# Second stage: loads of h and of the composites issued from ScalarE's queue

## The chip, the cores and the metric

One Trainium2 chip, eight cores, each with one image of the batch of eight. The time of a run is in microseconds of the slowest core; the figure for a kernel is the median of its runs.

## The reference, cut to what matters

```python
# x: (8, 64, 256, 256); C = 256 channels; P = 8
x = conv1x1(x, w_in) + b_in                      # 64 -> 256 channels
xp = patches of 8 x 8
x = irfft2(rfft2(xp) * fft_filter)               # a filter of its own for each channel
x = depthwise_conv7x7(x, w_dw) + b_dw
x = gelu(x, approximate=False)
x = conv1x1(x, w_out) + b_out                    # 256 -> 64 channels
```

## The kernel before

Each core works through its image in three parts, all in float32 split into a high and a low part for TensorE.

The **first stage** makes the first 1x1 convolution and stores its result in DRAM as `h_dram`, in 64 groups of four channels (960 KB a group). Beside it TensorE multiplies the filter of each channel with its 7x7 taps into one *composite* per channel, stored as `e_dram` (196 KB a group).

The **second stage**, `composites_applied_then_conv_out`, applies them, channel by channel. It has three buffers for h (`H_SLOTS`) and three for the raw composites `eraw` (`E_SLOTS`), two for the gelu result `g`, and four of PSUM (`BUFS`). Group k is made of the channels 4k to 4k+3:

- SyncE issues all transfers from one program and into one queue. It loads the first groups, and then for each k: `load_h(k + 2)`, `load_e(k + 3)`, `store_g(k)`. `load_h` waits until VectorE has used up the buffer's former group (`h_lo`), `load_e` until its former composites are used (`e_lo`). `store_g` waits after each gelu of the group (L523, one small transfer for each into the SBUF tile `direct`), and then issues five stores of the whole group (L528).
- ScalarE: for each channel c it makes a quarter of the high parts of the composites of group k + 2 (`composite_hi`, L662: it waits for `e_loaded`), and then gelu of channel c (L683), which waits for the matmuls of its pair of channels (`mm_done`). At the first channel of a group (`j == 0`) it also waits until the stores out of that buffer of g have landed (`g_stored`, `direct_put`).
- VectorE: for each channel it adds the bias to h (L759, `h_hi`), makes a quarter of the low parts of the composites of group k + 1 (L732, `e_lo`), and the low part of h (L767, `h_lo`). It runs up to four channels ahead of TensorE (`V_SLOTS`), which `mm_done` gates.
- TensorE: 72 matmuls (L600) for each pair of channels, after `h_lo` and `e_lo` of the pair and after the gelus of the pair two before it.
- GpSimd copies one row of each group into h (`put_last`), also after `h_lo`.

The **third part** loads the gelu results back and makes the second 1x1 convolution (L643); SyncE issues its loads and stores.

Of the kernel before, what the change touches and what calls it, by code (L numbers as in the profile page):

```python
# [36 lines left out]
GRP = 4  # L37
BANK = 512
DMA = 16
# [3 lines left out]
def real(ap):  # L43

    return ap.bitcast(F32R)


def wait(eng, sem, count):

    if count > 0:  # L50
        eng.wait_ge(sem, count)
# [347 lines left out]
def composites_applied_then_conv_out(nc, sems, b_in_r, b_dw_r, e_dram, h_dram, h_last, w_out_t, b_out_c, g_dram, y):  # L399
# [6 lines left out]


    GROUPS, _, STORED, _, BX = h_dram.shape
    BY = STORED + 1
    C, D = w_out_t.shape  # L410
# [17 lines left out]
    E_SLOTS = 3  # L428
    V_SLOTS = 4
    H_SLOTS = 3  # L430
# [22 lines left out]
    with ExitStack() as ctx:  # L453
# [9 lines left out]
        eraw = n.sbuf("eraw", [128, E_SLOTS, SPREAD, GRP, SPREAD])  # L463
        ehi = n.sbuf("ehi", [128, E_SLOTS, 2, GRP, E_ROWS, BLK_X])
        elo = n.sbuf("elo", [128, E_SLOTS, 2, GRP, E_ROWS, BLK_X])
        h = n.sbuf("h", [128, H_SLOTS, BY, GRP, BX])
# [9 lines left out]
        e_loaded = [n.sem(f"e_loaded{i}") for i in range(E_SLOTS)]  # L476
        h_loaded, h_put = [n.sem(f"h_loaded{i}") for i in range(H_SLOTS)], n.sem("h_put")
        zero = n.sem("zero")
        h_hi, h_lo = n.sem("h_hi"), n.sem("h_lo")
        e_hi, e_lo = n.sem("e_hi"), n.sem("e_lo")  # L480
# [17 lines left out]
        def window(q):  # L498

            c0 = 1 if q % BLK_X < HALO else 0  # L500
            if q < DIRECT:
                return direct[:, :, q, :, c0:c0 + BX]
            i, l = divmod(q - DIRECT, LOAD)
            return graw[:, i % SLOTS, :, l, :, c0:c0 + BX]

        @block.sync
        def _(sp):
            def load_e(k):
                wait(sp, e_lo, 4 * (k - E_SLOTS + 1))
                sp.dma_start(eraw[64:128, k % E_SLOTS].rearrange("p r c x -> p (r c x)"), e_dram[k]  # L510
                             ).then_inc(e_loaded[k % E_SLOTS], DMA)

            def load_h(k):
                wait(sp, h_lo, GRP * (k - H_SLOTS + 1))
                sp.dma_start(h[:, k % H_SLOTS, 0:STORED].rearrange("p y j b -> p (y j b)"),  # L515
                             h_dram[k].rearrange("p y j b -> p (y j b)")).then_inc(h_loaded[k % H_SLOTS], DMA)

            def store_g(k):
                for j in range(GRP):

                    sp.wait_ge(g_done, k * GRP + j + 1)
                    f, c = divmod(k * GRP + j, 128)
                    sp.dma_start(direct[c:c + 1, f].rearrange("o l t c -> o l (t c)"),  # L523
                                 g[FIRST_DIRECT[j % 2]:FIRST_DIRECT[j % 2] + DIRECT, k % 2, j, 0:BY].rearrange("l t c -> l (t c)")
                                 ).then_inc(direct_put[k % 2], DMA)

                for parity, parts, px, t0 in G_STORES:
                    sp.dma_start(g_dram[k * GRP:(k + 1) * GRP, px, :].rearrange("(i o) p t -> o p i t", o=2)[parity],  # L528
                                 g[parts, k % 2, parity::2, t0:t0 + BY].rearrange("p i t c -> p i (t c)")
                                 ).then_inc(g_stored[k % 2], DMA)  # L530

            def load_g(i):

                wait(sp, y_done, DIRECT + (i - SLOTS + 1) * LOAD if i >= SLOTS else 0)
                px = (DIRECT + i * LOAD + FIRST_PX) % PX
                if i == LOADS - 1:
                    for l in range(LOAD):
                        for f in range(KH):
                            sp.dma_start(graw[:, i % SLOTS, f, l].rearrange("p t c -> p (t c)"),
                                         g_dram[f * 128:(f + 1) * 128, px + l, :]).then_inc(last_loaded[l], DMA)  # L540
                    return
                for f in range(KH):
                    sp.dma_start(graw[:, i % SLOTS, f].rearrange("p l t c -> p l (t c)"),
                                 g_dram[f * 128:(f + 1) * 128, px:px + LOAD, :]).then_inc(gelu_loaded[i % SLOTS], DMA)

            def store_y(r):

                for done in y_out:
                    sp.wait_ge(done, (r + 1) * BLK_X // 2)
                sp.dma_start(y.rearrange("d (t s) w -> d t s w", s=BLK_Y)[:, :, r, :], yb[r % 2 * D:(r % 2 + 1) * D]  # L550
                             ).then_inc(y_stored[r % 2], DMA)

            load_h(0)
            load_e(0)
            for t, src in ((b_in, b_in_r), (b_dw, b_dw_r)):
                sp.dma_start(t[:], src.to_broadcast([128, C])).then_inc(b_loaded, DMA)
            load_e(1)
            load_h(1)
            load_e(2)
            sp.dma_start(w[:], w_out_t.rearrange("(f p) d -> p f d", p=128)).then_inc(w_loaded, DMA)  # L560
            sp.dma_start(bias[:], b_out_c).then_inc(w_loaded, DMA)
            for k in range(GROUPS):
                if k + H_SLOTS - 1 < GROUPS:
                    load_h(k + H_SLOTS - 1)
                if k + E_SLOTS < GROUPS:
                    load_e(k + E_SLOTS)
                store_g(k)

            for sem in g_stored:
                sp.wait_ge(sem, G_DMAS * DMA * GROUPS // 2)  # L570
            for sem in direct_put:
                sp.wait_ge(sem, GRP * DMA * GROUPS // 2)

            for i in range(EARLY):
                load_g(i)
            for r in range(BLK_Y):

                for q in range(r * BLK_X, (r + 1) * BLK_X, LOAD):
                    i = (q - DIRECT) // LOAD + SLOTS
                    if EARLY <= i < LOADS:  # L580
                        load_g(i)
                store_y(r)
            for sem in y_stored:
                sp.wait_ge(sem, DMA * BLK_Y // 2)
# [70 lines left out]

        @block.scalar
        def _(act):
            def composite_hi(k, d, half):
                act.wait_ge(e_loaded[k % E_SLOTS], DMA * (k // E_SLOTS + 1))
                wait(act, mm_done, (k - E_SLOTS + 1) * GRP)  # L660
                comp = eraw[64:128, k % E_SLOTS, :, :, REACH[d]].rearrange("p r c x -> p c r x")
                act.copy(real(ehi[64 * half:64 * half + 64, k % E_SLOTS, d, :,  # L662
                                  PATCH * half:PATCH * half + SPREAD, 0:comp.shape[3]]), comp).then_inc(e_hi, 1)

            AHEAD = E_SLOTS - 1

            act.wait_ge(zero, 14)
            for k in range(AHEAD):
                for part in range(4):
                    composite_hi(k, part % 2, 1 - part // 2)  # L670
            act.wait_ge(b_loaded, 2 * DMA)
            for c in range(C):
                k, j = divmod(c, GRP)
                if k + AHEAD < GROUPS:
                    composite_hi(k + AHEAD, j % 2, 1 - j // 2)
                if j == 0:

                    wait(act, g_stored[k % 2], G_DMAS * DMA * (k // 2))
                    wait(act, direct_put[k % 2], GRP * DMA * (k // 2))


                act.wait_ge(mm_done, c + 2 - c % 2)
                act.activation(g[:, k % 2, j],  # L683
                               ps[:, c % BUFS, AT[c % 2]:AT[c % 2] + TY * TROW].rearrange("p (t c) -> p t c", c=TROW)[:, :, 0:TX],
                               ACT.Gelu, bias=b_dw[:, c:c + 1]).then_inc(g_done, 1)

            act.wait_ge(w_loaded, 2 * DMA)
            for q in range(STEPS + LAG):
                if q < STEPS:

                    if q < DIRECT:
                        for sem in direct_put:
                            act.wait_ge(sem, GRP * DMA * GROUPS // 2)
                    elif q >= STEPS - LOAD:
                        act.wait_ge(last_loaded[q % LOAD], DMA * KH)
                    else:
                        i = (q - DIRECT) // LOAD
                        act.wait_ge(gelu_loaded[i % SLOTS], DMA * KH * (i // SLOTS + 1))
                    wait(act, y_done, q - HI_SLOTS + 1)
                    act.copy(real(ghi[:, q % HI_SLOTS]), window(q)).then_inc(g_hi, 1)  # L700
                if q >= LAG and (q - LAG) % 2 == 0:
                    src, dst = put_y(act, q - LAG)
                    act.activation(dst, src, ACT.Identity, bias=bias[:, 0:1]).then_inc(y_out[0], 1)  # L703
# [148 lines left out]
```

## Time and profile before

| | |
|---|---|
| median of 3 runs | 1398.76 us (1388.18 to 1400.52) |
| profiled execution, its own time | 1381.39 us |
| its span, slowest core (core 5) | 1379.6 us |
| spans of the eight cores | 1363.3 to 1379.6 us |
| second stage, first to last matmul, core 5 | 405.58 to 1108.52 us of the span |

The profile is of one execution, on its slowest core. The rows below come from the page of that profile and from questions to its trace. PE is TensorE's matmul, DVE VectorE, ACT ScalarE, SPq the program of SyncE, in which the issue of a transfer takes time; a name such as sp_eraw is the tile `eraw` of the second stage. "A <- B" is "A waited for B". PEclk is the clock that TensorE was granted, as a share of 2.4 GHz.

### The profile page before, as it was taken

The numbers are of one execution on the slowest core, as the hardware profiler recorded it, in microseconds if no ns is written. First come the engines' busy times: TensorE is split into PE (matmuls) and PEld (weight loads), VectorE is DVE, ScalarE is ACT, GpSimd is POOL, SyncE is SP. The second block draws the span as 40 slices with busy tenths as digits, with TensorE's granted clock in tenths as the row PEclk, the third lists the DMA queues.
The fourth block names the chain that finished last, engine by engine and source line by source line (L and its number), as shares of the span: only waits on it lengthen the run. The fifth ranks groups of instructions, "written<-read, shape, count | busy, mean of one in ns | idle before, by whom it ended". The sixth has DMA issues, their size and how long they took to land.

```text
span 1379.6 us, 31439 instructions; the slowest of 8 cores (1363.3 to 1379.6 us)
## 1 busy us (share of the span) xinstructions
PE 1167.4 (85%) x13072; PEld 1045.9 (76%) x13072; DVE 931.3 (68%) x1283; ACT 738.2 (54%) x1006; POOL 23.0 (2%) x73
## 2 busy tenths in 40 slices
PE   3988899899939899989988998989888978877776
PEld 3988898899939899889888998988888943333333
DVE  4757675667646666666666666655666659988887
ACT  2646555566524444454444444434445368877776
POOL 0000000000010000000000000000000000000000
PEclk9989999999969999999999999999999999999999
DMA  8499999999876878888778777786877679999994
GB/s 178 123 259 290 249 300 266 244 264 291 248 193 168 223 207 216 213 210 223 200 200 200 200 212 204 204 220 174 221 209 204 173 254 315 328 328 328 318 327 101
DMA packets 249332, 320.24 MB, mean 232 GB/s; under 512 B 15116, under 2 KB 195942, under 8 KB 242150
## 3 DMA queue, kind: packets, MB, share of 16 engines
q1 hardware_dynamic: 249190, 318.22, 84.0%
q8 instruction: 104, 1.70, 0.6%
q14 instruction: 38, 0.31, 0.1%
HBM read 156.42 MB, written 153.09 MB: 224 GB/s over the span
## 4 chain that ended last, share of the span: by engine, by line
DMA 25%; PE 14%; DVE 10%; SPq 8%; ACT 7%; issue 7%; ACTq 0%; POOL 0%; DVEq 0%
DMA sp_eraw<-composites 22%; PE out_ps L600 10%; SPq L528 6%; PE out_ps L643 4%; DVE h_last L780 3%; DVE out_graw L777 3%; ACT sp_g L683 3%; ACT sp_ehi L662 2%; ACT out_ghi L700 2%; DVE sp_lo L767 1%; DMA y<-h_last 1%; DVE sp_elo L732 1%; SPq L515 1%; SPq L523 1%; DVE out_direct L777 1%
## 5 line engine op out<-in xcount | busy, mean ns | idle before, releaser
L600 PE MATMUL out_ps<-sp_hi,sp_ehi 64*128 64x272 f32 (+9 forms) x3072 | 474.8, 302 | 90.1 <-DVE sp_lo L767 89.9
L600 PE MATMUL out_ps<-sp_lo,sp_ehi 64*128 64x272 f32 (+9 forms) x3072 | 469.6, 299 | 0.0
L600 PE MATMUL out_ps<-sp_hi,sp_elo 64*128 64x272 f32 (+9 forms) x3072 | 468.3, 298 | 0.0
L600 PEld LDWEIGHTS out_ps<-sp_hi,sp_ehi 64*128 64x128 f32 (+1 forms) x3072 | 308.0, 183 | 99.6 <-DVE sp_lo L767 75.8
L662 ACT CAST sp_ehi<-sp_eraw 64x448 fp32r<-64x448 f32 (+1 forms) x256 | 135.4, 530 | 345.6 <-DMA sp_eraw<-composites 341.0
L600 PEld LDWEIGHTS out_ps<-sp_hi,sp_elo 64*128 64x128 f32 (+1 forms) x3072 | 308.8, 184 | 0.0
L600 PEld LDWEIGHTS out_ps<-sp_lo,sp_ehi 64*128 64x128 f32 (+1 forms) x3072 | 308.8, 184 | 0.0
L759 DVE TENSOR_SCALAR sp_hi<-sp_h,sp_b_in 128x512 fp32r<-128x512 f32 x256 | 124.1, 485 | 162.1 <-DMA sp_h<-hidden 105.0
L643 PE MATMUL out_ps<-out_ghi,out_w_parts 128*64 128x512 f32 x512 | 167.1, 408 | 61.2 <-DVE out_graw L777 49.2
L683 ACT ACTIVATE sp_g<-out_ps,sp_b_dw 128x561 f32<-128x561 f32 x256 | 186.4, 730 | 58.4 <-PE out_ps L600 52.9
L732 DVE TENSOR_TENSOR sp_elo<-sp_eraw,sp_ehi 64x448 fp32r<-64x448 f32 (+1 forms) x256 | 144.1, 563 | 90.2 <-ACT sp_ehi L662 85.6
L767 DVE SCALAR_TENSOR_TENSOR sp_lo<-sp_h,sp_b_in,sp_hi 128x512 fp32r<-128x512 f32 x256 | 192.9, 754 | 8.3
L238 PE MATMUL in_psx<-in_w_hi,in_xsplit 128*128 128x256 f32 x512 | 143.3, 308 | 39.1 <-DVE in_xsplit L354 16.5
L643 PEld LDWEIGHTS out_ps<-out_ghi,out_w_parts 128*64 128x64 f32 x512 | 62.4, 137 | 139.8 <-DVE out_graw L777 92.0
L777 DVE TENSOR_TENSOR out_graw<-out_graw,out_ghi 128x1024 fp32r<-128x1024 f32 x112 | 136.3, 1227 | 25.2 <-ACT out_ghi L700 23.9
L238 PEld LDWEIGHTS in_psx<-in_w_hi,in_xsplit 128*128 128x128 f32 x512 | 102.0, 199 | 43.5 <-issue 26.2
L239 PE MATMUL in_psx<-in_w_lo,in_xsplit 128*128 128x256 f32 x512 | 134.2, 291 | 0.0
L700 ACT CAST out_ghi<-out_graw 128x1024 fp32r<-128x1024 f32 x112 | 112.9, 1057 | 0.7
L703 ACT ACTIVATE h_last<-out_ps,out_bias 64x512 f32<-64x512 f32 x64 | 82.3, 1285 | 53.4 <-PE out_ps L643 33.8
L239 PEld LDWEIGHTS in_psx<-in_w_lo,in_xsplit 128*128 128x128 f32 x512 | 102.4, 200 | 0.0
L265 PE MATMUL in_tp<-in_wdw_mov,in_tap_tab 128*128 128x192 f32 (+2 forms) x784 | 100.0, 281 | 0.2 <-DVE in_shifted L294 0.2
L265 PEld LDWEIGHTS in_tp<-in_wdw_mov,in_tap_tab 128*128 128x128 f32 x784 | 96.8, 200 | 0.6 <-issue 0.4
(55 smaller groups left out, 1093.1 us busy)
## 6 DMA issues: line engine op xcount, KB each, us to landing
sp_h<-hidden SPq DMA_DIRECT2D x64, 960.0 KB, 10.2
out_graw<-gelu SPq DMA_DIRECT2D x54, 1056.0 KB, 13.1
hidden<-in_h_first SPq DMA_DIRECT2D x64, 512.0 KB, 5.8
hidden<-h_last SPq DMA_DIRECT2D x56, 512.0 KB, 6.5
gelu<-sp_g SPq DMA_DIRECT2D x64, 363.0 KB
gelu<-sp_g SPq DMA_DIRECT2D x64, 330.0 KB
in_xs<-x SPq DMA_DIRECT2D x32, 512.0 KB, 8.6
y<-h_last SPq DMA_DIRECT2D x16, 1024.0 KB, 15.1
```

What stands on the lines that cost most here:

```text
L238: pe.matmul(out, lhs, real(whi[:, :]), start=True, stop=False)
L239: mm = pe.matmul(out, lhs, real(wlo[:, :]), start=False, stop=True)
L265: mm = pe.matmul(tp[a % 2][:, at // BANK, at % BANK:at % BANK + wide], real(tap_tab[:, (X * 2 * ROWS + t) * 2 * PATCH:][:, 0:128]), real(w ...
L600: return pe.matmul(bank[0:rows * BLK_X, r0 + down - t0:r1 + down - t0, 0:cols], real(weights[:, at * BLK_X:(at + rows) * BLK_X]), real(v[p ...
L643: mm = pe.matmul(y_ps[0:D, q % NB].rearrange("p (t c) -> p t c", c=BX), real(w_parts[:, f, a]), real(v[:, f]), start=i == 0, stop=i == len ...
L662: act.copy(real(ehi[64 * half:64 * half + 64, k % E_SLOTS, d, :, PATCH * half:PATCH * half + SPREAD, 0:comp.shape[3]]), comp).then_inc(e_h ...
L683: act.activation(g[:, k % 2, j], ps[:, c % BUFS, AT[c % 2]:AT[c % 2] + TY * TROW].rearrange("p (t c) -> p t c", c=TROW)[:, :, 0:TX], ACT.G ...
L700: act.copy(real(ghi[:, q % HI_SLOTS]), window(q)).then_inc(g_hi, 1)
L732: dve.tensor_tensor(real(elo[64 * half:64 * half + 64, k % E_SLOTS, d, :, PATCH * half:PATCH * half + SPREAD, 0:cols]), comp, ehi[64:128, ...
L759: dve.tensor_scalar(real(big), src, in_bias, None, ALU.add).then_inc(h_hi, 1)
L767: dve.scalar_tensor_tensor(real(rest), src, in_bias, big, ALU.add, ALU.subtract).then_inc(h_lo, 1)
L777: dve.tensor_tensor(real(window(q)), window(q), ghi[:, q % HI_SLOTS], ALU.subtract).then_inc(g_lo, 1)
```

## The change

SyncE keeps the stores of the second stage, the biases and the weights. The functions `load_h` and `load_e` move into ScalarE's program. ScalarE issues the first six loads ahead of its first cast: h of groups 0 to 2, composites of 0 to 2. Later it issues at the first channel of each group k, after that channel's `composite_hi` and ahead of the gelu's waits: `load_h(k + 3)`, which waits for `h_lo` up to the last channel of group k, and `load_e(k + 4)`, which waits for `e_lo` of group k + 1 (at k = 0 also `load_e(3)`). Buffers and semaphores are the same.

```diff
@@ SyncE
-            def load_e(k):
-            def load_h(k):
...
-            load_h(0)
-            load_e(0)
             for t, src in ((b_in, b_in_r), (b_dw, b_dw_r)):
                 sp.dma_start(t[:], src.to_broadcast([128, C])).then_inc(b_loaded, DMA)
-            load_e(1)
-            load_h(1)
-            load_e(2)
...
             for k in range(GROUPS):
-                if k + H_SLOTS - 1 < GROUPS:
-                    load_h(k + H_SLOTS - 1)
-                if k + E_SLOTS < GROUPS:
-                    load_e(k + E_SLOTS)
                 store_g(k)
@@ ScalarE
+            def load_e(k):
+                wait(act, e_lo, 4 * (k - E_SLOTS + 1))
+                act.dma_start(eraw[64:128, k % E_SLOTS].rearrange("p r c x -> p (r c x)"), e_dram[k]
+                             ).then_inc(e_loaded[k % E_SLOTS], DMA)
+
+            def load_h(k):
+                wait(act, h_lo, GRP * (k - H_SLOTS + 1))
+                act.dma_start(h[:, k % H_SLOTS, 0:STORED].rearrange("p y j b -> p (y j b)"),
+                             h_dram[k].rearrange("p y j b -> p (y j b)")).then_inc(h_loaded[k % H_SLOTS], DMA)
+
+            load_h(0)
+            load_e(0)
+            load_e(1)
+            load_h(1)
+            load_e(2)
+            load_h(2)
...
                 if k + AHEAD < GROUPS:
                     composite_hi(k + AHEAD, j % 2, 1 - j // 2)
                 if j == 0:
+                    if k + H_SLOTS < GROUPS:
+                        load_h(k + H_SLOTS)
+                    if k == 0:
+                        load_e(E_SLOTS)
+                    if k + E_SLOTS + 1 < GROUPS:
+                        load_e(k + E_SLOTS + 1)
 
                     wait(act, g_stored[k % 2], G_DMAS * DMA * (k // 2))
```

## Rows read from the trace of the kernel before

**Rows 1.** The page, part 4: the chain that ended last.

```profile
DMA 25%; PE 14%; DVE 10%; SPq 8%; ACT 7%; issue 7%; ACTq 0%; POOL 0%; DVEq 0%
DMA sp_eraw<-composites 22%; PE out_ps L600 10%; SPq L528 6%; PE out_ps L643 4%; DVE h_last L780 3%; DVE out_graw L777 3%; ACT sp_g L683 3%; ACT sp_ehi L662 2%; ACT out_ghi L700 2%; DVE sp_lo L767 1%; DMA y<-h_last 1%; DVE sp_elo L732 1%; SPq L515 1%; SPq L523 1%; DVE out_direct L777 1%
```

**Rows 2.** Waits, core 5: who waited for whom, us in total, times, longest us.

```profile
ACT sp_ehi L662 <- DMA sp_eraw<-composites: 341.0, 63, 14.2
DVE sp_hi L759 <- DMA sp_h<-hidden: 105.0, 43, 5.1
...
PE out_ps L600 <- DVE sp_lo L767: 89.9, 46, 23.5
...
ACT sp_g L683 <- PE out_ps L600: 52.9, 34, 5.2
```

**Rows 3.** The chain in order of time: start us, us, what.

```profile
940.05 11.93 DMA sp_eraw<-composites
...
955.80 9.73 PE out_ps L600 x140
...
970.15 0.50 SPq L523
...
972.34 2.09 SPq L528
...
974.93 0.44 SPq L515
...
975.42 10.66 DMA sp_eraw<-composites
```

**Rows 4.** Timeline of ScalarE without stalls: start us, us, line, operation, idle before.

```profile
417.25 0.73 ACT L683 ACTIVATE sp_g<-out_ps,sp_b_dw 128x561 f32<-128x561 f32 x1 [2.10 <-PE out_ps L600]
...
418.51 0.73 ACT L683 ACTIVATE sp_g<-out_ps,sp_b_dw 128x561 f32<-128x561 f32 x1
...
421.95 0.73 ACT L683 ACTIVATE sp_g<-out_ps,sp_b_dw 128x561 f32<-128x561 f32 x1 [2.11 <-PE out_ps L600]
```

**Rows 5.** Windows: busy of PE, PEld, DVE, ACT, POOL, then PEclk, DMA share, GB/s.

```profile
405.58:1108.52 702.94, 636.30 (x9216) 626.70 (x9216) 441.12 (x760) 317.78 (x504) 17.60 (x61) 0.97 0.77 202
405.58:412.50 6.92, 6.92 (x76) 6.92 (x78) 3.33 (x6) 1.71 (x2) 0.29 (x1) 0.66 0.29 99
500.00:600.00 100.00, 89.62 (x1334) 87.66 (x1332) 66.09 (x114) 49.32 (x79) 2.60 (x9) 1.00 0.83 219
933.40:938.40 5.00, 5.00 (x46) 5.00 (x48) 3.33 (x6) 1.47 (x4) 0.29 (x1) 0.50 0.49 113
946.00:951.00 5.00, 5.00 (x80) 5.00 (x78) 3.07 (x6) 1.49 (x3) 0.29 (x1) 1.00 0.45 78
1130.00:1320.00 190.00, 147.43 (x568) 71.19 (x566) 167.62 (x143) 149.84 (x142) 0.00 (x0) 0.99 1.00 322
```

**Rows 6.** Timeline of TensorE, first matmul after a wait (idle in brackets).

```profile
933.36 0.60 PE L600 MATMUL out_ps<-sp_hi,sp_ehi 64*128 64x272 f32 x2 [3.59 <-DVE sp_lo L767]
```

**Rows 7.** Source lines 515 and 510: issue ns min/median/max, and time to landing.

```profile
L515 SPq DMA_DIRECT2D sp_h<-hidden x64: 319/452/2081, 389.0 to 1085.5; - x64
...
DMA to landing us min/median/max: 7.3/10.2/13.1
...
L510 SPq DMA_DIRECT2D sp_eraw<-composites x64: 457/840/2091, 389.3 to 1074.9; - x64
...
DMA to landing us min/median/max: 6.6/10.5/12.9
```

**Rows 8.** Timeline of SyncE: its five stores of gelu in one group.

```profile
935.34 4.17 SPq L528 DMA_DIRECT2D gelu<-sp_g  x5
```

**Rows 9.** Timeline of VectorE, channels 4k+2 and 4k+3: first and last piece.

```profile
945.55 0.49 DVE L759 TENSOR_SCALAR sp_hi<-sp_h,sp_b_in 128x512 fp32r<-128x512 f32 x1 [0.95 <-PE out_ps L600]
...
949.19 0.76 DVE L767 SCALAR_TENSOR_TENSOR sp_lo<-sp_h,sp_b_in,sp_hi 128x512 fp32r<-128x512 f32 x1
```

More of the change, by code:

```diff
@@ L507, in _ @@
         def _(sp):
-            def load_e(k):
-                wait(sp, e_lo, 4 * (k - E_SLOTS + 1))
-                sp.dma_start(eraw[64:128, k % E_SLOTS].rearrange("p r c x -> p (r c x)"), e_dram[k]
-                             ).then_inc(e_loaded[k % E_SLOTS], DMA)
-            def load_h(k):
-                wait(sp, h_lo, GRP * (k - H_SLOTS + 1))
-                sp.dma_start(h[:, k % H_SLOTS, 0:STORED].rearrange("p y j b -> p (y j b)"),
-                             h_dram[k].rearrange("p y j b -> p (y j b)")).then_inc(h_loaded[k % H_SLOTS], DMA)
             def store_g(k):
```

## Prediction

> **What bounds the kernel now.** Start with the chain that ended last [rows 1]. Its largest piece is no engine: 22% of the span is one kind of transfer, the 196 KB loads of the composites into eraw, all of them in the second stage. Next, the table of waits [rows 2]: ScalarE stands 341.0 us in 63 waits for these loads ahead of its casts (L662), VectorE 105.0 us in 43 for the loads of h, and TensorE 89.9 us in 46 for what VectorE makes from both. The gelu (L683) waits for matmuls alone, never for a store. The order of a wait is read from the chain, piece by piece [rows 3]: load of the composites 11.93 us, casts, VectorE's subtractions, 9.73 us of matmuls, gelus, SyncE's five stores of gelu (one alone takes 2.09 us to issue), the issue of the h load 0.44 us, then the next load of composites, 10.66 us. So the loop closes through SyncE's program: load_e(k+3) stands behind store_g(k-1), which waits for the last gelu of its group; ScalarE needs the load one group later, and holds the next gelus back until it has landed.
>
> How much of the stage is TensorE's own work? Where nothing is late, two gelus that each wait for a pair of channels stand 4.70 us apart (417.25 and 421.95) [rows 4]. The stage has 128 pairs, and its matmuls (9216 = 128 x 72, so no record is missing) fill 702.94 us at a mean granted clock of 0.97 [rows 5]. Per group of four channels that is 702.94 / 64 = 10.98 us, against 2 x 4.70 = 9.41 us without stalls. The first pair runs from 405.58 to about 412.50 with the clock at 0.66, after the change of stage: 6.92 - 4.70 = 2.22 us that stay. Floor of the stage: 128 x 4.70 + 2.2 = 604 us, so 99 us lie between now and the floor. Of that, 89.9 less the 23.5 us ahead of the first matmul (its longest wait) = 66 us are waits, and most of the rest is the clock, which stands at its lower level (1.2 GHz, a share of 0.50) for a while after some of them, as from 933.4 to 938.4 us after one of 3.6 us [rows 5, 6]: 0.03 x 703 = 21 us.
>
> **The change, part by part.** *Removed from SyncE:* 64 issues of h and 64 of e, median 0.45 and 0.84 us [rows 7], 1.29 us a group, with their waits on h_lo and e_lo. SyncE then does stores only: five gelu stores in 4.17 us [rows 8] and four direct ones at about 0.5 us [rows 3], 6.2 us of a group of 9.4, and no store waits for more than gelu. POOL's put_last waits for h_lo itself and passes no moved step.
>
> *Moved in time:* the composites of k+4 are asked for where k+3 were, and h of k+3 where k+2 was, one group (9.4 us) more ahead. At the stall-free pace the e load goes out about 5.7 us after the pair that ends group k-1 (next part), and its cast comes two groups and 2 us after that pair: 18.8 + 2.0 - 5.7 = 15.1 us for a landing of 10.5 us median, 12.9 at most [rows 7]. The h load has 5 x 4.70 - 4.9 = 18.6 us for 10.2, 13.1 at most. So both are in time with 2 us left even at their slowest, as long as they land no later than now. That takes off the 66 us of waits, and with them most of the 21 us of clock, together with the small delays in between: 99 us at the best end.
>
> *Added to ScalarE:* at channel 4k, after its cast, a wait for h_lo of channel 4k+3, two issues, and a wait for e_lo that is met by then (VectorE makes that composite ahead of the last h_lo). Queued behind it: gelu(4k), which TensorE needs two pairs later (PSUM has four buffers) and which SyncE's stores need. Its price, step by step: in a stretch without stall VectorE starts on the pair 4k+2 with the matmuls' end at 945.55 and ends its last h_lo at 949.19 + 0.76 = 949.95 [rows 9], 4.40 us later; two issues at the medians end at 951.24; gelu(4k) could have started at 945.55 + 4.70 = 950.25, so it is 1.0 us late. gelu, cast, gelu take 419.24 - 417.25 = 1.99 us [rows 4]: done at 953.23. TensorE asks for them at 945.55 + 9.41 = 954.96. The added wait is hidden with 1.7 us left; once the two issues take over 1.29 + 1.73 = 3.0 us, each further us is a us of the group. Their longest are 2.08 and 2.09 us [rows 7]; how long ScalarE takes to issue a DMA no row shows, as all issues are SyncE's. Bounds: nothing, and 4.17 - 3.02 = 1.15 us a group (74 us). I take nothing, nearest to the median rows of the same two DMAs.
>
> *The first issues:* six loads in ScalarE's queue ahead of its first cast, some 3 us of issue in time in which it waits anyway (its first cast waits for its load); the biases no longer stand behind h(0) and e(0). Bounds -2 to +2 us; I take 0.
>
> **What the transfers allow.** The stage moves 202 GB/s x 702.94 us / 64 = 2.22 MB a group [rows 5], and at the floor's 9.44 us that is 235 GB/s. The highest mean in a long stretch of the stage is 219 GB/s, at a DMA share of 0.83; at that rate a group takes 2.22 / 0.219 = 10.1 us, the stage 649 us. On the other hand the engines idle while a load is awaited (946 to 951 us: share 0.45, 78 GB/s), and run at 322 GB/s in the third stage. So the stage should end between 604 and 649 us. I take the middle, 627 us: both engines and transfers would then be at over 90% of what they have shown, where some waits must come back. The gain is 703 - 627 = 76 us; 6 us of it I leave to ScalarE's issues that overlap SyncE's stores (0.1 us a group, an estimate between nothing and 1.15): **70 us**. Nothing else of the program is touched. Profiled execution: 1381.4 - 70 = 1311 us (its span 1379.6 to 1310). The median of the runs lies 17 us above that execution; I take off the same 70 us: **1329 us**.
>
> **Against this stands a rule** of the Trainium skill (DMA: Bandwidth & Descriptors, Issuing engines are not separate DMA queues): DMAs from several engines run on the same 16 DMA engines and interleave, and a second issuer saves only issue time. No run here shows two issuers yet. By it the time would follow rival B, and the forecast agrees with it in one thing, that it counts on no faster transfer, only on an earlier one.
>
> **The rivals.** *B, the transfers set the pace as they do now.* If loads and stores in flight together deliver no more than the stage's 202 GB/s, each load lands later by what it was asked for earlier; the group stays at 2.22 / 0.202 = 11.0 us: 1399 us, no change. For it: the landings of 10 us for an h load whose 983 kB take 3.1 us at the 322 GB/s of the third stage, so they queue already [rows 5, 7]. Against: the idle stretch above. Half-way cases (210 to 219 GB/s) give 1372 to 1345.
>
> *C, slower: ScalarE's issue queues behind SyncE's.* The loads are issued about 4.4 to 5.7 us after a pair's end, and SyncE is at its five stores just then. If the two issuers share one generator in order, an issue waits for the rest of the stores, up to 4.17 us: two issues 1.29 + 4.17 = 5.46, over the point of 3.0 by 2.4 us, a group of 9.4 + 2.4 = 11.9 us: 64 x 0.9 = 58 us slower than now, 1457 us, more where a wait brings the clock down. It turns slower than now from issues of 4.6 us a group. For it: single stores that take SyncE 2.09 us to issue [rows 3]. Against: the longest of h or e is half of what is needed.
>
> *D, the loads go out no earlier than now*, because ScalarE itself arrives late at channel 4k, or its wait for h_lo is long: it would still be a group ahead by number, so this costs only part of the gain; 1365 to 1399 us.
>
> **How the numbers follow.** Forecast (1300 to 1357 us, the floor of 604 and the transfers' 649 with the issues' upper end in part): 0.72. B 0.12, two thirds of it half-way. C 0.07. D 0.09, half of it under 1385. A measurement of this kernel tells about 1%, 14 us, from no change. Faster by over 1%: 0.72 + 0.08 + 0.04 = 0.84; within: 0.09; slower: 0.07. The range for 8 in 10 goes from the floor, 1398.8 - 99 = 1300, to 1374, which takes in the half-way cases of B.
>
> **What would show it.** Right: ScalarE's wait for eraw falls from 341 us to under 60, VectorE's for h under 40, TensorE's for sp_lo under 40 (23 of them ahead of the stage); matmuls of the stage in 610 to 645 us, clock 0.99; the rate in the stage up to 220 to 235 GB/s; landings of e and h as long as now or longer; chain through TensorE. New: ScalarE waiting about 1 us a group for sp_lo. Wrong: B if the rate stays near 202 and the waits for eraw stay; C if gelu stands behind issues on ScalarE of over 3 us a group and TensorE waits for g_done; and a gelu that waits for a store of g, of which there is none now, would show that the loads hold the stores up: a cost that I put at nothing, since the five are issued 0.5 + 4.17 = 4.7 us after the group's last gelu, and their buffer is written again 9.41 + 4.70 - 1.99 = 12.1 us after it, which leaves 7.4 us, and 1.7 us more before TensorE waits. No row shows when a store lands; at the 13.1 us of the slowest h load it would cost 4.0 us a group.

## The result, and the profile after

The changed kernel is faster: 1334.3 us against 1395.3 (medians of 4 runs each), ratio 0.956 with a 95% interval of 0.950 to 0.962. One run of the changed kernel, and one each of E4 and E5 below, were slowed by a lower clock on one half of the cores; ratios and the medians of the table below leave them out. The forecast was 1329 us. Its profiled execution spans 1333.4 us against 1379.6.

The chain that ended last in the profile after, shares of the span, the answer to [rows 1]:

```profile
PE 23%; DMA 21%; DVE 9%; issue 6%; SPq 5%; ACT 5%; ACTq 1%; DVEq 0%
PE out_ps L581 20%; DMA gelu<-sp_g 14%; DMA y<-h_last 5%; SPq L518 5%; PE out_ps L624 3%; DVE h_last L784 3%; DVE out_graw L781 3%; ACT sp_g L687 2%; ACT sp_ehi L660 2%; ACT out_ghi L704 2%; DVE sp_elo L736 1%; DVE sp_lo L771 1%; DMA sp_b_dw<-b_dw_r 1%; DVE out_direct L781 1%; SPq L513 1%
```

Loads of the composites are out of it. TensorE's matmuls of the second stage now lead with 20%, and a new transfer follows: 14% for gelu<-sp_g, the **stores** of gelu (L518), which no gelu waited for before. The waits tell the same (who waited for whom, us in total, times, longest), beside [rows 2]; the numbers of lines have moved: L687 is the gelu, L660 the cast, L581 the matmul, L736 and L771 the low parts of the composites and of h:

```profile
ACT sp_g L687 <- DMA gelu<-sp_g: 167.2, 33, 6.8
...
ACT sp_g L687 <- DVE sp_elo L736: 68.0, 17, 4.5
...
PE out_ps L581 <- DVE sp_lo L771: 50.5, 29, 25.2
...
ACT sp_g L687 <- DVE sp_lo L771: 42.2, 9, 5.2
ACT sp_g L687 <- PE out_ps L581: 36.1, 31, 3.4
...
ACT sp_ehi L660 <- DMA sp_eraw<-composites: 21.3, 2, 18.3
```

ScalarE's wait for composites fell from 341.0 to 21.3 us, both times at the start of the stage, and VectorE's 105.0 us for h are gone. But gelu waits 167.2 us for its stores. Its 110.2 us for VectorE (68.0 and 42.2) take in the issues of the two loads that stand ahead of it: in the group shown under E2, the low part of h that load_h waits for ends at 893.53, the two issues end at 895.46, and gelu starts at 895.59. The profile names sp_elo there, since a piece of it ended last, at 895.42; but the load of the composites had been issued at 893.93 and had not waited for that piece.

The chain in order of time shows how such a wait closes the loop (start us, us, what), where [rows 3] showed the loads:

```profile
875.00 11.49 DMA gelu<-sp_g
...
886.51 0.02 ACT sp_g L687
...
889.13 9.73 PE out_ps L581 x141
...
900.90 0.50 SPq L513
...
903.08 1.33 SPq L518
...
904.45 13.49 DMA gelu<-sp_g
```

Here the stores of a group land 11.49 and 13.49 us after the start of the last of their five issues, and the gelu two groups on, which writes the same buffer of g, stands and waits. The whole stage, from its first matmul to the end of its last one (window, busy time of PE, PEld, DVE, ACT and POOL, then PEclk, DMA share, GB/s), answers to the first of [rows 5]:

```profile
411.76:1058.57 646.81, 619.10 (x9216) 611.12 (x9216) 442.58 (x760) 318.20 (x503) 17.59 (x61) 0.99 0.77 220
```

646.8 us against 702.9: 56.1 us less, at a clock of 0.99 instead of 0.97. The span shrank by 46.2 only. The stage begins 6.2 us later, 4.5 of that because the first stage, which is the same in both, ended later in this execution (GpSimd's wait for its start is 392.2 us instead of 387.7), 1.7 between the issue of the first load and the first matmul; and what follows the stage took 3.7 us more. -56.1 + 6.2 + 3.7 = -46.2.

How long ScalarE takes to issue the two loads, and when they land, by source line, beside [rows 7]:

```profile
L646 ACTq DMA_DIRECT2D sp_h<-hidden x64: 321/327/1067, 393.4 to 1024.5; - x64
...
DMA to landing us min/median/max: 6.1/10.6/16.6
...
L641 ACTq DMA_DIRECT2D sp_eraw<-composites x64: 453/1514/2876, 393.9 to 1014.8; - x64
...
DMA to landing us min/median/max: 6.8/11.3/15.6
```

### The profile page after: what moved, and what is told of

The parts are those of the page before. It is cut to its first block, busy times and chain, and to the rows that moved or that the text cites. A ratio compares the mean times of both kernels' runs of the same rounds, so it can differ in the third digit from the quotient of the medians.

```text
span 1333.4 us, 31439 instructions; the slowest of 8 cores (1314.9 to 1333.4 us)
## 1 busy us (share of the span) xinstructions
PE 1154.4 (87%) x13072; PEld 1032.4 (77%) x13072; DVE 931.9 (70%) x1283; ACT 737.7 (55%) x1006; POOL 23.0 (2%) x73
## 4 chain that ended last, share of the span: by engine, by line
PE 23%; DMA 21%; DVE 9%; issue 6%; SPq 5%; ACT 5%; ACTq 1%; DVEq 0%
PE out_ps L581 20%; DMA gelu<-sp_g 14%; DMA y<-h_last 5%; SPq L518 5%; PE out_ps L624 3%; DVE h_last L784 3%; DVE out_graw L781 3%; ACT sp_g L687 2%; ACT sp_ehi L660 2%; ACT out_ghi L704 2%; DVE sp_elo L736 1%; DVE sp_lo L771 1%; DMA sp_b_dw<-b_dw_r 1%; DVE out_direct L781 1%; SPq L513 1%
## 5 line engine op out<-in xcount | busy, mean ns | idle before, releaser
L581 PE MATMUL out_ps<-sp_hi,sp_ehi 64*128 64x272 f32 (+8 forms) x3072 | 468.8, 297 | 50.7 <-DVE sp_lo L771 50.5
L581 PE MATMUL out_ps<-sp_lo,sp_ehi 64*128 64x272 f32 (+8 forms) x3072 | 464.4, 294 | 2.2 <-issue 2.2
L581 PE MATMUL out_ps<-sp_hi,sp_elo 64*128 64x272 f32 (+8 forms) x3072 | 463.0, 293 | 0.0
L687 ACT ACTIVATE sp_g<-out_ps,sp_b_dw 128x561 f32<-128x561 f32 x256 | 186.5, 730 | 318.3 <-DMA gelu<-sp_g 167.2
L581 PEld LDWEIGHTS out_ps<-sp_hi,sp_ehi 64*128 64x128 f32 (+1 forms) x3072 | 301.2, 178 | 58.5 <-DVE sp_lo L771 32.5
L581 PEld LDWEIGHTS out_ps<-sp_lo,sp_ehi 64*128 64x128 f32 (+1 forms) x3072 | 302.4, 178 | 2.4 <-issue 2.4
L581 PEld LDWEIGHTS out_ps<-sp_hi,sp_elo 64*128 64x128 f32 (+1 forms) x3072 | 302.4, 178 | 0.0
L736 DVE TENSOR_TENSOR sp_elo<-sp_eraw,sp_ehi 64x448 fp32r<-64x448 f32 (+1 forms) x256 | 144.1, 564 | 128.9 <-ACT sp_ehi L660 124.7
L771 DVE SCALAR_TENSOR_TENSOR sp_lo<-sp_h,sp_b_in,sp_hi 128x512 fp32r<-128x512 f32 x256 | 192.9, 754 | 8.3
L238 PE MATMUL in_psx<-in_w_hi,in_xsplit 128*128 128x256 f32 x512 | 144.1, 309 | 42.2 <-DVE in_xsplit L354 17.2
L660 ACT CAST sp_ehi<-sp_eraw 64x448 fp32r<-64x448 f32 (+1 forms) x256 | 135.6, 531 | 27.4 <-DMA sp_eraw<-composites 21.3
## 6 DMA issues: line engine op xcount, KB each, us to landing
sp_h<-hidden ACTq DMA_DIRECT2D x64, 960.0 KB, 10.6
```

The costliest lines, as they stand in the source:

```text
L238: pe.matmul(out, lhs, real(whi[:, :]), start=True, stop=False)
L581: return pe.matmul(bank[0:rows * BLK_X, r0 + down - t0:r1 + down - t0, 0:cols], real(weights[:, at * BLK_X:(at + rows) * BLK_X]), real(v[p ...
L687: act.activation(g[:, k % 2, j], ps[:, c % BUFS, AT[c % 2]:AT[c % 2] + TY * TROW].rearrange("p (t c) -> p t c", c=TROW)[:, :, 0:TX], ACT.G ...
L736: dve.tensor_tensor(real(elo[64 * half:64 * half + 64, k % E_SLOTS, d, :, PATCH * half:PATCH * half + SPREAD, 0:cols]), comp, ehi[64:128, ...
L771: dve.scalar_tensor_tensor(real(rest), src, in_bias, big, ALU.add, ALU.subtract).then_inc(h_lo, 1)
```

## The experiments

So two questions were open. Which part of the change gave the gain: that loads are asked for a group earlier, or that they have a queue of their own? And why does the stage stay some 40 us above its floor, at which the forecast's best end put it? Every kernel was run beside the kernel before on the same chip: E1 to E4 on one chip, where before took 1389.0 us, E5 to E8 on another, with 1386.6. The ratios are to these, so kernels are compared by ratio. The stage is measured on the profiled slowest core; the next column has its shortest and longest time among the eight cores of the same execution. The last column counts, of 60 loads of h (the first four left out), those issued while SyncE was issuing the five stores of a group.

| kernel | median us | ratio to before (95%) | stage us | eight cores us | gelu's wait for stores us | h loads among stores |
|---|---|---|---|---|---|---|
| before (profiled execution) | 1395.3 | | 702.9 | 684 to 705 | none | 0 |
| changed | 1334.3 | 0.956 (0.950 to 0.962) | 646.8 | 632 to 649 | 167.2 | 60 |
| E1 one queue, asked for a group earlier | 1301.3 | 0.937 (0.930 to 0.943) | 611.2 | 610 to 612 | 25.7 | 0 |
| E2 ScalarE's queue, order as before | 1298.4 | 0.936 (0.931 to 0.941) | 608.8 | 609 to 610 | 2.3 | 0 |
| E3 changed, loads at third channel | 1346.1 | 0.971 (0.965 to 0.977) | 661.4 | 643 to 662 | 174.2 | 34 |
| E4 changed, three buffers of g | 1316.8 | 0.949 (0.943 to 0.955) | 613.1 | 610 to 613 | none | 60 |
| E5 changed, loads at fourth channel | 1299.5 | 0.937 (0.934 to 0.940) | 615.2 | 610 to 617 | none | 0 |
| E6 changed, composites alone | 1296.2 | 0.935 (0.932 to 0.938) | 610.9 | 609 to 613 | 10.2 | 0 |
| E7 changed, h alone | 1320.6 | 0.952 (0.949 to 0.956) | 627.7 | 621 to 628 | 140.5 | 60 |
| E8 before, loads ahead of stores | 1296.6 | 0.934 (0.931 to 0.938) | 616.3 | 612 to 616 | 191.8 | 0 |

The diffs below leave out the first loads, ahead of the loops, which move with the later ones.

**E1, one queue, one group earlier.** The loads go back to SyncE, in the changed kernel's order:

```diff
             for k in range(GROUPS):
-                if k + H_SLOTS - 1 < GROUPS:
-                    load_h(k + H_SLOTS - 1)
-                if k + E_SLOTS < GROUPS:
-                    load_e(k + E_SLOTS)
+                if k + H_SLOTS < GROUPS:
+                    load_h(k + H_SLOTS)
+                if k == 0:
+                    load_e(E_SLOTS)
+                if k + E_SLOTS + 1 < GROUPS:
+                    load_e(k + E_SLOTS + 1)
                 store_g(k)
```

Expected:

> All transfers stay in SyncE's one queue, but its loads are asked for one group earlier, in the order of the changed kernel (h of k+3 and composites of k+4 ahead of the stores of group k). Theory 1 (the gain is the earlier request): most of it is here, 1320 to 1350 us, ScalarE's wait for eraw under 60 us; the stores of gelu, alone in front of the loads, land in time, so that gelu waits little for them. Theory 2 (the gain is the second queue, in which loads do not stand behind stores): no gain, over 1380 us, waits for eraw near 340 us.

Measured: 1301 us, and the stage at its floor, 611.2 us at a clock of 1.00:

```profile
413.74:1024.89 611.15, 610.96 (x9216) 609.66 (x9216) 445.00 (x760) 318.69 (x503) 17.63 (x61) 1.00 0.87 232
```

TensorE is busy for all but 0.2 us of it. Theory 1 holds and theory 2 falls: a second queue is not needed. It is more than theory 1 had asked for: the ratio, 0.937, lies clear of the changed kernel's 0.956.

**E2, ScalarE's queue, nothing further ahead.**

```diff
                 if j == 0:
-                    if k + H_SLOTS < GROUPS:
-                        load_h(k + H_SLOTS)
-                    if k == 0:
-                        load_e(E_SLOTS)
-                    if k + E_SLOTS + 1 < GROUPS:
-                        load_e(k + E_SLOTS + 1)
+                    if k + H_SLOTS - 1 < GROUPS:
+                        load_h(k + H_SLOTS - 1)
+                    if k + E_SLOTS < GROUPS:
+                        load_e(k + E_SLOTS)
```

Expected:

> ScalarE issues the loads in its own queue, but no further ahead than SyncE did (at channel 4k: h of k+2, composites of k+3). Theory 1: the composites are asked for some 9 us before their cast at the stall-free pace and land after about 11, so most of the waits for eraw are back: 1365 us or more. Theory 2: as fast as the changed kernel, 1325 to 1340 us.

Measured: 1298 us, with no stall at all in the stage:

```profile
411.34:1020.12 608.78, 608.76 (x9216) 608.42 (x9216) 445.08 (x760) 316.87 (x502) 17.63 (x61) 1.00 0.82 235
```

So theory 1, as I had put it, falls too: a group more of look-ahead is not needed either. Theory 2, which gave 1325 to 1340 us, missed as well. Each half of the change by itself reaches the floor, and both together do not. What differs is the moment of the issue; E5 tests it. ScalarE's queue (ACTq) and SyncE's (SPq) in E2, from the timelines (start us, us, what):

```profile
887.34 0.73 ACT L684 ACTIVATE sp_g<-out_ps,sp_b_dw 128x561 f32<-128x561 f32 x1 [2.10 <-PE out_ps L581]
887.64 0.33 ACTq L646 DMA_DIRECT2D sp_h<-hidden  x1
...
890.09 4.66 SPq L518 DMA_DIRECT2D gelu<-sp_g  x5
```

The loads of E2 wait for nothing new, so ScalarE's program, which runs ahead of its datapath, issues them at 887.64, in the middle of the gelus of the group before, 2.45 us ahead of the five stores. All 60 loads of h come ahead of the stores like this one. Composites asked for there land after 8.7 us (median), in time. In the changed kernel the wait for h_lo of the *last* channel of the group moves the same two issues among the stores:

```profile
892.78 0.75 DVE L771 SCALAR_TENSOR_TENSOR sp_lo<-sp_h,sp_b_in,sp_hi 128x512 fp32r<-128x512 f32 x1
...
891.70 4.15 SPq L518 DMA_DIRECT2D gelu<-sp_g  x5
...
893.56 0.33 ACTq L646 DMA_DIRECT2D sp_h<-hidden  x1
893.93 1.53 ACTq L641 DMA_DIRECT2D sp_eraw<-composites  x1
...
895.59 0.73 ACT L687 ACTIVATE sp_g<-out_ps,sp_b_dw 128x561 f32<-128x561 f32 x1 [3.86 <-DVE sp_elo L736]
```

**E3, loads at the third channel.** The waits of the loads themselves have then long been met.

```diff
-                if j == 0:
+                if j == 2:
                     if k + H_SLOTS < GROUPS:
                         load_h(k + H_SLOTS)
...
                         load_e(k + E_SLOTS + 1)
+                if j == 0:
```

Expected:

> The changed kernel with the loads issued at the third channel of each group instead of the first, about 2.5 us later at the stall-free pace: after the stores of the group before are issued and before the next ones, and after h_lo has long come. Theory A (what is left above the floor are stores of gelu that share the DMA engines with the loads issued in the same moments): gelu's wait for stores falls from 167 us to under 70, second stage from 647 to 612 to 632 us, in all 1305 to 1322 us. Theory B (what is left is ScalarE's added wait for VectorE, 110 us, and its issues): the waits for VectorE vanish, those for stores stay at 150 us or more, and the stage gets shorter too, by up to 15 us. Theory C (the DMA engines are simply full): stage within 5 us of 647, waits for stores stay.

Measured: 1346 us; the stage 661.4 us, gelu's wait for stores 174.2 us, that for VectorE gone. None of the three theories gave this: it got slower. The moment of issue was only in part the one that I had worked out, behind the stores. In 34 of 60 groups the loads went out among the five stores, as at 892.95, while SyncE issued its five from 890.17 to 894.69. In the other 26 they went out behind the last store, and in each of these the gelu that stands ahead of them in ScalarE's program had itself waited for stores, as at 884.99:

```profile
884.99 0.73 ACT L689 ACTIVATE sp_g<-out_ps,sp_b_dw 128x561 f32<-128x561 f32 x1 [6.24 <-DMA gelu<-sp_g]
885.19 0.33 ACTq L646 DMA_DIRECT2D sp_h<-hidden  x1
...
890.17 4.52 SPq L518 DMA_DIRECT2D gelu<-sp_g  x5
...
892.95 0.33 ACTq L646 DMA_DIRECT2D sp_h<-hidden  x1
```

So E3 does not test theory A, whose loads were to go out behind the stores. Of theory B it shows that ScalarE's added wait for VectorE, 110 us in the changed kernel, disappeared and the stage got no shorter; that this wait is hidden, E4 shows. Why E3 is slower than the changed kernel no run takes apart.

**E4, three buffers of g**, with 8 columns instead of 16 taking the direct way, to make room.

```diff
+    G_SLOTS = 3
...
-    DIRECT = 16
+    DIRECT = 8
...
-                    wait(act, g_stored[k % 2], G_DMAS * DMA * (k // 2))
-                    wait(act, direct_put[k % 2], GRP * DMA * (k // 2))
+                    wait(act, g_stored[k % G_SLOTS], G_DMAS * DMA * (k // G_SLOTS))
+                    wait(act, direct_put[k % G_SLOTS], GRP * DMA * (k // G_SLOTS))
```

Expected:

> The changed kernel with a third buffer for g, so that a store of gelu has one group more to land; to make room in SBUF, 8 instead of 16 columns go the direct way, so two more groups of columns are loaded back in the third part (1 MB each, up to some 8 us there; its second stage stores 66 KB a group more to DRAM and less into SBUF). Theory A: gelu's wait for stores is gone, second stage 612 to 625 us. Theory B: the stage stays at 640 to 650 us, ScalarE waits for VectorE instead. Theory C: the stage stays near 640 us and other transfers (h, composites) are waited for instead.

Measured: the stage at 613.1 us, as theory A has it, though the loads go out among the stores as in the changed kernel, and ScalarE still waits 85 us for VectorE and stands 74 us more ahead of a gelu where the profile shows nothing that it waited for:

```profile
ACT sp_g L688 <- PE out_ps L582: 117.3, 79, 4.1
...
ACT sp_g L688 <- DVE sp_elo L737: 85.0, 24, 3.9
ACT sp_g L688 <- issue: 74.2, 23, 3.3
```

These are hidden: without the wait for stores the stage is 34 us shorter, on the eight cores' medians 28 us (638.9 to 610.8). The edit also halves the columns that go the direct way, and no run has that alone. The gain in time is smaller, 1317 us with an interval that overlaps that of the changed kernel: the third part now loads more, and what follows the stage takes 289.2 us instead of 274.8.

**E5, loads at the fourth channel**, a moment like that of E2, with the changed kernel's loads.

```diff
-                if j == 0:
+                if j == 3:
                     if k + H_SLOTS < GROUPS:
                         load_h(k + H_SLOTS)
...
+                if j == 0:
```

Expected:

> The changed kernel with the loads at the fourth channel of each group. ScalarE's program passes a load's issue as soon as the gelu ahead of it has its matmuls, so they go out some 0.3 us after the pair that ends the group, 2 to 2.5 us ahead of the first of its five stores; the buffers that they ask for are the same. Theory P (what the change loses is the moment: loads in ScalarE's queue that are issued while SyncE's stores are under way let these land late): waits of gelu for stores under 20 us, second stage 609 to 616 us, 1293 to 1308 us in all. Theory Q (it is the depth: loads a group further ahead take the DMA engines from the stores wherever they are put): stage 635 us or more, 1325 us or more.

Measured: 1300 us, stage 615.2 us, no wait for stores. Theory P: with the same loads, queue and depth, the moment alone takes the loss back. On its timelines the loads go out at 885.23, 2.56 us ahead of the five stores at 887.79:

```profile
885.23 0.33 ACTq L646 DMA_DIRECT2D sp_h<-hidden  x1
...
887.79 3.78 SPq L518 DMA_DIRECT2D gelu<-sp_g  x5
```

**E6, the composites alone on ScalarE**, at the changed kernel's place; h from SyncE.

```diff
             for k in range(GROUPS):
+                if k + H_SLOTS < GROUPS:
+                    load_h(k + H_SLOTS)
                 store_g(k)
...
                 if j == 0:
-                    if k + H_SLOTS < GROUPS:
-                        load_h(k + H_SLOTS)
```

Expected:

> The composites (196 KB a group) are loaded from ScalarE's queue at the changed kernel's place; h (960 KB) from SyncE's queue, one group further ahead than before, right behind the stores of the group before. Theory P: the little that overtakes the stores costs little: stage 609 to 620 us, gelu waits for stores under 60 us, 1293 to 1315 us. Theory R (it is the issue of two loads on ScalarE, 1.8 us, and its added wait for VectorE): the wait on e_lo and the longer of the two issues stay, so the stage stays at 630 us or more.

Measured: 1296 us, stage 610.9 us, 10.2 us of waits for stores. Theory P.

**E7, h alone on ScalarE**, the composites from SyncE.

```diff
             for k in range(GROUPS):
+                if k == 0:
+                    load_e(E_SLOTS)
+                if k + E_SLOTS + 1 < GROUPS:
+                    load_e(k + E_SLOTS + 1)
                 store_g(k)
...
-                    if k == 0:
-                        load_e(E_SLOTS)
-                    if k + E_SLOTS + 1 < GROUPS:
-                        load_e(k + E_SLOTS + 1)
```

Expected:

> The other half: h from ScalarE's queue at the changed kernel's place, the composites from SyncE's queue one group further ahead than before. Theory P: the 960 KB are what holds the stores up: gelu waits for stores 100 us or more, stage 630 to 660 us, 1315 to 1345 us. Theory R: with only the short issue left on ScalarE (0.33 us) the stage comes down to 620 us or less.

Measured: 140.5 us of waits for stores in 39 times, as theory P has it, but the stage, 627.7 us, lies just below its range: 19 of the 38 us between the changed kernel and E2 come back. Theory R, which gave 620 us or less, falls. The ratio's interval overlaps that of the changed kernel, but the stage is shorter on all eight cores, 621 to 628 us against 632 to 649. So the 960 KB of h, issued among the stores in all 60 groups, cost about half of the loss alone. The composites are harmless there alone (E6). Whether the other half is theirs beside h, or comes of their issue on ScalarE, no run takes apart.

**E8, before, loads first.** One queue, one issuer; SyncE issues the two loads between the direct stores and the five stores of the group before:

```diff
             def store_g(k):
                 for j in range(GRP):
...
+                if k + H_SLOTS < GROUPS:
+                    load_h(k + H_SLOTS)
+                if k + E_SLOTS + 1 < GROUPS:
+                    load_e(k + E_SLOTS + 1)
                 for parity, parts, px, t0 in G_STORES:
...
-                if k + H_SLOTS - 1 < GROUPS:
-                    load_h(k + H_SLOTS - 1)
-                if k + E_SLOTS < GROUPS:
-                    load_e(k + E_SLOTS)
                 store_g(k)
```

Expected:

> The kernel before with one queue and one issuer, and no second look-ahead: SyncE only issues the two loads ahead of the five stores of gelu instead of behind them, about 4.2 us earlier. Theory S (what bounded the kernel before was the place of the load behind the stores, in SyncE's program and in its queue): most of the gain is here too, 1295 to 1330 us, ScalarE's wait for eraw under 100 us. Theory T (one queue cannot bring a load in time with a request in the same group, only a group more or a queue more does): 1360 us or more, waits for eraw over 200 us.

Measured: 1297 us, stage 616.3 us. Theory S, in full: no second queue and no further look-ahead is needed, only that SyncE issues the loads some 4 us earlier and ahead of the stores. The waits show both sides of it:

```profile
ACT sp_g L685 <- DMA gelu<-sp_g: 191.8, 59, 4.4
...
ACT sp_ehi L664 <- DMA sp_eraw<-composites: 25.4, 15, 12.7
PE out_ps L602 <- DVE sp_lo L769: 24.9, 6, 21.7
```

The stores are now behind the loads, and gelu waits for them in 59 of 64 groups, 3.3 us each and 4.4 at most; TensorE is idle for only 4.8 us of the stage (616.3 less 611.6 busy). Waits of this length are nearly all inside ScalarE's slack. Those of the changed kernel are not: there they are 5.1 us on average and up to 6.8, and TensorE is idle for 27.7 us (646.8 less 619.1).

No version's median went below 1296 us. E1, E2, E5, E6 and E8 cannot be told apart: their intervals all overlap. The three kernels with h among the stores and two buffers of g (changed, E3, E7) have the longest stages next to the kernel before. By what means such loads hold the stores up inside the DMA engines, no run shows.

## Why the prediction was right, and where it was not

- *What bounds the kernel.* Right: the composites behind SyncE's stores. E8, which does no more than move the two loads ahead of the five stores, takes the whole gain and more.
- *The floor.* 604 us forecast; the stage without a stall takes 608.8 us (E2). Pairs of channels there come 4.71 and 4.79 us apart by turns, and I had taken 4.70 for all.
- *Loads in time.* Right: 341.0 to 21.3 us, 105.0 us to none. Landings of 11.3 us (e) and 10.6 us (h) at the median, hardly longer than before; single ones reached 15.6 and 16.6 us, over my bounds, and still came in time, but for two of the first three loads of composites.
- *ScalarE's added wait and issues.* Right that they are hidden: E4 has them, and its stage is within 5 us of E2's. Their size was off: 1.29 us forecast for the two issues, 0.33 + 1.51 = 1.84 us at the medians, under the 3.0 us from which they would count. Rival C's time did not come. Something like its slow issue did: the composites' load takes 1.51 us to issue behind that of h among SyncE's stores, and 0.47 and 0.46 us ahead of the stores (E2, E5). Among the stores but without h before it, it takes 0.45 (E6).
- *Transfers.* The result is wrong in its cause. I put the stage halfway to 649 us because 219 GB/s was the highest mean rate seen; E2 runs at 235 GB/s over the whole stage with no stall, so the rate was what the waits left, no limit. That term should have been nothing instead of 23 us. Some waits did come back, as I had written, but by the moment of the loads and not by a full rate.
- *The stores.* **The step that failed**: that the loads hold the stores up was "a cost that I put at nothing", with an upper end of 4.0 us a group in the last sentence and none of it in the sum. It measured 32 us by E5 (the same loads, issued ahead of the stores), 34 by E4 (a third buffer) and 38 by E2, all on the profiled cores: 0.5 to 0.6 us a group. By the medians of the eight cores it is 27 to 29 us. I had counted that a store may land 7.4 us after the end of its last issue before gelu waits, and 1.7 us later before TensorE does; in the 33 groups that waited, gelu started 8.6 to 13.1 us after it.
- *The sum.* 70 us forecast, 61 measured by the medians. In the stage of the profiled core 70 against 56: 29 us too many held back (23 for transfers, 6 for ScalarE's issues), 43 too few (38 for stores, 5 in the floor). That the time came out near is luck: these errors cancel in part. Two signs of being right missed: the stage took 646.8 us against 610 to 645, and TensorE's wait for sp_lo is 50.5 us against under 40.
- *Rival B and the rule.* The rule of the Trainium skill (DMA: Bandwidth & Descriptors, Issuing engines are not separate DMA queues) agrees with the runs in that a second issuer brings no faster transfers: E1 and E8, with one issuer, are as fast as E2 with two. Rival B's unchanged time does not follow from it: what counted was *when* the loads were issued.
- *The first issues.* From the first load's issue to the first matmul 388.97 to 405.58 us before, 393.44 to 411.76 after: 1.7 us lost, within the bounds of -2 to +2 us.

## What to carry to other kernels

A transfer that lands late may be one asked for late, as here: look at what stands ahead of it in its issuer's program before giving it a queue of its own. Moving a load earlier moves it into something: mark on the timeline when the other transfers of the loop are issued, how long each may take to land, and put the large loads where those with a tight deadline are not. A second buffer's slack belongs in the sum as a deadline for its store, as a load's lead does.

## What was not expected

ScalarE's program runs ahead of its datapath: loads that stand behind a gelu and a cast (E5) or two of each (E2) in the program were issued 0.1 us (E5) and 0.2 us (E2, median) after the start of the first of these gelus, once the last unmet wait ahead of them had come. In E2 the load at 887.64 goes out ahead of the cast at 888.10 that stands before it in the program. In these runs the place in the program said which waits gate an issue, not after which work it goes out. And the DMA engines carried 235 GB/s through the second stage at a share of 0.82, where the same transfers at worse moments made 202 GB/s at 0.77 (before).
